# A four-layer message-passing network: node stage spread over three engines, the maximum in one reduction, the first loads reordered

## The edit

`norm` takes the inverse root as exp(-0.5 ln v) on ScalarE and one Newton step on VectorE, in place of an integer seed and three Newton steps on VectorE, and writes its output on ScalarE; while ScalarE works, `node_unit` hands out "gap" steps, at which `steps` returns, unless it was asked to finish a part (99 steps). The sums of b1 and b2 are put on TensorE as matmuls of the identity into the same accumulation; the copies of the bf16 parts and the product of `cm` with `npd` are put on ScalarE. `most` takes one reduction over all slots in place of the halving steps. The layer's first loads are issued in another order, and the wait for `pack` is moved behind the first block's adds. The same edits to the general path, which doesn't run here, are left out.

```diff
@@ -228,7 +228,7 @@
                 except StopIteration as e:
                     return e.value
 
-        def norm(V, src, width, out):
+        def norm(V, A, src, width, out):
 
             for s in (0, 1):
                 q = V(VE.bn_stats(st[:, s, :], src[:, s, 0:width]))
@@ -238,15 +238,29 @@
                 q = V(VE.bn_aggr(mv[:, s, :], st[:, s, :]))
             yield
             vwait(q)
-            q = V(VE.tensor_scalar(nwf[:, 0, :], mv[:, :, 1], LN_EPS, None, ALU.add))
+            root, half, by, shift = (nwf[:, i, :] for i in range(4))
+            q = V(VE.tensor_scalar(half, mv[:, :, 1], LN_EPS, -0.5, ALU.add, ALU.mult))
+
+            AE.wait_ge(ve_s, q)
+            q = A(AE.activation(by, half, ACT.Ln, scale=-2.0))
+            AE.wait_ge(ae_s, q)
+            q = A(AE.activation(root, by, ACT.Exp, scale=-0.5))
+            for _ in range(3):
+                yield "gap"
+            VE.wait_ge(ae_s, q)
+            for c in (0, 1):
+                q = V(VE.scalar_tensor_tensor(by[:, c:c + 1], root[:, c:c + 1], half[:, c:c + 1],
+                                              root[:, c:c + 1], ALU.mult, ALU.mult))
             yield
-            q = yield from rsqrt_steps(V, nwf[:, 0, :], nwf[:, 1, :], nwf[:, 2, :],
-                                       nwf[:, 3, :], nwi[:, 0, :], q)
             vwait(q)
+            q = V(VE.scalar_tensor_tensor(root, by, 1.5, root, ALU.add, ALU.mult))
+            yield
+            vwait(q)
+            q = V(VE.scalar_tensor_tensor(shift, mv[:, :, 0], -1.0, root, ALU.mult, ALU.mult))
+            AE.wait_ge(ve_s, q)
             for s in (0, 1):
-                q = V(VE.tensor_scalar(out[:, s, 0:width], src[:, s, 0:width], mv[:, s, 0:1],
-                                       nwf[:, 1, s:s + 1], ALU.subtract, ALU.mult))
-            yield
+                q = A(AE.activation(out[:, s, 0:width], src[:, s, 0:width], ACT.Identity,
+                                    bias=shift[:, s:s + 1], scale=root[:, s:s + 1]))
             return q
 
         def encode_edges(P, A, ctx, begin):
@@ -1271,26 +1285,24 @@
 
                 def most(d):
 
-                    n, src = S.S[d], xb[d % 2]
-                    q = max(k["over"][d], k["add"][d])
+                    vwait(max(k["over"][d], k["add"][d]))
                     if d >= 2:
                         VE.wait_ge(ae_s, k["cm"][d - 2])
-                    while n > 2:
-                        m = -(-n // 2)
-                        vwait(q)
-                        q = V(VE.tensor_tensor(mx[:, 0:64 * m], src[:, 0:64 * m],
-                                               src[:, 64 * (n - m):64 * n], ALU.max))
-                        n, src = m, mx
-                        yield
+                    q = V(VE.tensor_reduce(mx[:, 0:64], x_of(d, 0, S.S[d]).rearrange(
+                        "p (s f) -> p f s", f=64), AX.X, ALU.max))
+                    yield
                     vwait(q)
-                    q = k["topx"][d] = V(VE.scalar_tensor_tensor(
-                        top_x[:, d % 2, :], mx[:, 0:64], 0.0, mx[:, 64:128], ALU.max, ALU.max))
+                    q = k["topx"][d] = V(VE.tensor_scalar(top_x[:, d % 2, :], mx[:, 0:64], 0.0,
+                                                          None, ALU.max))
                     u, i = S.where[d]
                     AE.wait_ge(ve_s, q)
                     if u >= 2:
                         AE.wait_ge(ve_s, k["node", "den"][u - 2])
-                    k["cm"][d] = A(AE.activation(cm[:, u % 2, i, :], top_x[:, d % 2, :], ACT.Exp,
-                                                 scale=nt[:, 0:1]))
+                    q = A(AE.activation(cm[:, u % 2, i, :], top_x[:, d % 2, :], ACT.Exp,
+                                        scale=nt[:, 0:1]))
+                    AE.wait_ge(ae_s, q)
+                    k["cm"][d] = A(AE.activation(cm[:, u % 2, i, :], cm[:, u % 2, i, :],
+                                                 ACT.Identity, scale=npd[:, d:d + 1]))
 
                 def sub(d, i):
                     a, b = slices(d)[i]
@@ -1350,12 +1362,7 @@
                     vwait(V.n)
                     if u - 1 in k["node", "z"]:
                         VE.wait_ge(ae_s, k["node", "z"][u - 1])
-                    for i, d in enumerate(blocks):
-                        VE.wait_ge(ae_s, k["cm"][d])
-                        q = V(VE.tensor_scalar(cm[:, u % 2, i, :], cm[:, u % 2, i, :],
-                                               npd[:, d:d + 1], None, ALU.mult))
-                    yield
-                    vwait(q)
+                    VE.wait_ge(ae_s, k["cm"][blocks[-1]])
                     q = V(VE.tensor_tensor(D, D, cm[:, u % 2, :, :], ALU.subtract))
                     yield
                     vwait(q)
@@ -1369,7 +1376,6 @@
                     vwait(max(q, q_num))
                     q = V(VE.tensor_tensor(na[:, 3, :, :], na[:, 2, :, :], na[:, 1, :, :],
                                            ALU.mult))
-                    V(VE.tensor_tensor(h[:, u, :], h[:, u, :], b2, ALU.add))
                     yield
                     vwait(q)
                     zz = z[:, u, :].rearrange("p (s f) -> p s f", s=2)
@@ -1380,20 +1386,20 @@
                                        na[:, 0, :, :].rearrange("p s f -> p (s f)"), ident))
                     AE.wait_ge(pe_s, q)
                     q = A(AE.copy(ot[:, :], NB[:, 0:128]))
+                    PE.matmul(NA[:, 0:256], ident, b1, start=True, stop=False)
                     yield
                     PE.wait_ge(ae_s, q)
-                    q = P(PE.matmul(NA[:, 0:256], ot[:, :], w1, start=True, stop=True))
+                    q = P(PE.matmul(NA[:, 0:256], ot[:, :], w1, start=False, stop=True))
                     yield "linear1"
                     VE.wait_ge(pe_s, q)
-                    q = V(VE.tensor_tensor(hb[:, :, :].rearrange("p s c -> p (s c)"), NA[:, 0:256],
-                                           b1, ALU.add))
-                    yield
-                    vwait(q)
-                    q = yield from norm(V, hb, 128, hb)
+                    q = yield from norm(V, A, NA[:, 0:256].rearrange("p (s c) -> p s c", s=2),
+                                        128, hb)
                     yield "normed"
-                    PE.wait_ge(ve_s, q)
+                    PE.wait_ge(ae_s, q)
                     for s in (0, 1):
                         q = P(PE.transpose(NB[:, 128 * s:128 * s + 128], hb[:, s, :], ident))
+                    PE.matmul(NA[:, 0:128], ident, b2, start=True, stop=False,
+                              skip_group_check=True)
                     yield "turned"
                     AE.wait_ge(pe_s, q)
                     q = A(AE.activation(yt[:, :, :], NB[:, 0:256].rearrange(
@@ -1401,14 +1407,16 @@
                     PE.wait_ge(ae_s, q)
                     for s in (0, 1):
                         q = P(PE.matmul(NA[:, 64 * s:64 * s + 64], yt[:, s, :], w2,
-                                        start=True, stop=True))
+                                        start=False, stop=True, skip_group_check=True))
                     yield "linear2"
                     VE.wait_ge(pe_s, q)
                     q = V(VE.tensor_tensor(h[:, u, :], h[:, u, :], NA[:, 0:128], ALU.add))
                     yield
                     vwait(q)
-                    q = yield from norm(V, h[:, u, :].rearrange("p (s f) -> p s f", s=2), 64, hb)
-                    vwait(q)
+                    q = yield from norm(V, A, h[:, u, :].rearrange("p (s f) -> p s f", s=2), 64,
+                                        hb)
+                    yield "gap"
+                    VE.wait_ge(ae_s, q)
                     q = V(VE.tensor_tensor(na[:, 1, :, :], hb[:, :, 0:64],
                                            lng.rearrange("p (s f) -> p s f", s=2), ALU.mult))
                     yield
@@ -1444,15 +1452,15 @@
                     parts = zb[:, r, :, 64:160].bitcast(BF16)
                     for part in range(3):
                         to = parts[:, :, 64 * part:64 * part + 64]
-                        vwait(q)
-                        q = V(VE.tensor_copy(to, left))
+                        AE.wait_ge(ve_s, q)
+                        q = A(AE.copy(to, left))
                         if part < 2:
-                            yield
-                            vwait(q)
+                            yield "gap"
+                            VE.wait_ge(ae_s, q)
                             q = V(VE.tensor_tensor(zr[:, part, :, :], left, to, ALU.subtract))
                             left = zr[:, part, :, :]
                             yield
-                    GP.wait_ge(ve_s, q)
+                    GP.wait_ge(ae_s, q)
                     for i, d in enumerate(blocks):
                         zs_at[u] = zs_l[r](GP.indirect_dma_start(
                             T["ztab"], bass.IndirectOffsetOnAxis(ap=wri[:, d:d + 1], axis=0),
@@ -1465,20 +1473,27 @@
```

(42 more changed lines are left out.)

## The program it belongs to

```python
def genconv(h, edge_attr, src, dst, w1, b1, g1, bb1, w2, b2, t):
    msg = relu(h[src] + edge_attr) + 1e-7
    m = msg * t
    seg_max = segment_max(m, dst)
    ex = exp(m - seg_max[dst])
    alpha = ex / (segment_sum(ex, dst)[dst] + 1e-16)
    out = h + segment_sum(msg * alpha, dst)
    z = relu(layernorm(out @ w1 + b1, g1, bb1))      # 64 -> 128
    return z @ w2 + b2                               # 128 -> 64

h = relu(layernorm(x)) @ enc_node_w + enc_node_b
e = edge_attr_64 @ enc_edge_w + enc_edge_b
h = genconv(h, e, ..., t[0])
for i in (1, 2, 3):
    h = h + genconv(relu(layernorm(h, ln_g[i], ln_b[i])), e, ..., t[i])
out = x + relu(layernorm(h, ln_g[0], ln_b[0]))
```

## Where the time went without the edit

| what | before |
|---|---|
| median of three executions | 6414.08 us (6402.83 to 6424.84) |
| profiled execution, its own time | 6423.57 us |
| span of its profile | 6419.2 us |
| busy: TensorE, VectorE, ScalarE, GpSimd | 4602.5, 4836.2, 1752.9, 4408.3 us |
| granted TensorE clock, mean | 0.817 |

### Its profile

How to read it: one execution, slowest core, us unless ns; L and a number is a source line. 1 busy time by engine, 2 the same in 40 slices (tenths; PEclk the granted TensorE clock), 3 DMA queues, 4 the chain that set the end, 5 groups by cost and what they waited for, 6 DMA issues and landing times. The chain is left out here.

```text
span 6419.2 us, 112465 instructions
## 1 busy us (share of the span) xinstructions
PE 4602.5 (72%) x44676; PEld 3215.8 (50%) x44676; DVE 4836.2 (75%) x10914; ACT 1752.9 (27%) x2619; POOL 4408.3 (69%) x3850
## 2 busy tenths in 40 slices
PE   6716888999947777774777777377777746767776
PEld 5705778888834444442444444244444433444443
DVE  9432555544359999994999999489999958888887
ACT  2403778776611111110111111011111101111111
POOL 2054767775367777775777787477777747777776
PEclk8956888776668888886888888688888878888887
DMA  8962555554365455434545454445544534444442
GB/s 345 417 207 79 213 224 193 216 183 166 122 201 171 162 180 169 169 129 130 169 169 174 165 170 159 115 151 173 177 169 161 179 122 142 155 164 166 159 158 85
DMA packets 313907, 1116.65 MB, mean 174 GB/s; under 512 B 138994, under 2 KB 142244, under 8 KB 252308
## 3 DMA queue, kind: packets, MB, share of 16 engines
q1 hardware_dynamic: 163444, 839.13, 35.3%
q0 software_dynamic: 134800, 214.63, 12.7%
q10 hardware_dynamic: 15120, 55.50, 2.1%
HBM read 859.44 MB, written 249.52 MB: 173 GB/s over the span
## 5 line engine op out<-in xcount | busy, mean ns | idle before, releaser
L1228 POOL DMA_INDIRECT gb<-ztab,ovi x2704 | 3167.1, 1171 | 970.6 <-issue 824.1
L1326 PE MATMUL bank<-ep_mid,keep 128*128 128x512 f32 (+3 forms) x3474 | 1615.7, 625 | 16.4 <-DVE ep_mid L1316 16.4
L1326 PEld LDWEIGHTS bank<-ep_mid,keep 128*128 128x128 f32 x3474 | 712.4, 208 | 885.2 <-issue 820.6
L1379 PE MATMUL bank<-keep,na 128*128 128x128 f32 x100 | 47.4, 474 | 1032.1 <-DVE na L1376 1032.1
L1292 ACT ACTIVATE cm<-top_x,nt 128x64 f32<-128x64 f32 x196 | 68.2, 348 | 2571.4 <-DVE top_x L1286 2571.4
L1065 POOL DMA_INDIRECT ecell<-zpw,ptg x588 | 609.1, 1036 | 227.5 <-issue 176.2
L1243 PE MATMUL bank<-zpw,oh_mid 128*128 128x64 bf16 x21609 | 661.9, 194 | 108.9 <-DMA oh_mid<-ohd 103.1
L1243 PEld LDWEIGHTS bank<-zpw,oh_mid 128*128 128x128 bf16 x21609 | 657.8, 99 | 150.4 <-issue 139.7
L905 PE MATMUL bank<-byk,zpw 88*88 88x102 f32 (+13 forms) x4608 | 634.8, 313 | 17.1 <-DVE zpw L886 13.3
L905 PEld LDWEIGHTS bank<-byk,zpw 88*88 88x88 f32 (+13 forms) x4608 | 603.7, 215 | 23.0 <-DVE zpw L886 15.8
L1260 DVE TENSOR_TENSOR xb<-bank,xb 128x512 f32<-128x512 f32 x784 | 534.7, 685 | 92.8 <-DMA xb<-ecell 92.5
(11 more groups left out here) (222 smaller groups left out, 6600.6 us busy)
## 6 DMA issues: line engine op xcount, KB each, us to landing
oh_mid<-ohd SPq DMA_DIRECT2D x147, 1568.0 KB
oh_last<-ohd SPq DMA_DIRECT2D x49, 1568.0 KB
ea_in<-in_ea SPq DMA_DIRECT2D x101, 512.0 KB, 8.1
enc<-es_out ACTq DMA_DIRECT2D x101, 512.0 KB
gb<-ztab,ovi POOLq DMA_INDIRECT x2704
ohd<-oh_lay SPq DMA_DIRECT2D x49, 576.0 KB
xb<-ecell SPq DMA_DIRECT2D x20, 1408.0 KB
ohd<-oh_lay SPq DMA_DIRECT2D x49, 512.0 KB
```

The source lines that it names most:

```text
L1228: at["g"][d] = ga_l[d % 2](GP.indirect_dma_start(gb[d % 2][:, 64 * v:64 * v + 64], None, T["ztab"], bass.IndirectOffsetOnAxis(ap=ovi[:, i: ...
L1326: q = PE.matmul(both[d % 2][:, 0:w], ident, rows[:, 128 * (c - a):128 * (c - a) + w], start=(c == 0), stop=(c + 4 >= S.S[d]), skip_group_c ...
```

## Timing with the edit

The edit saved 1.4% of the run time.

The changed kernel takes 6326.45 us, median of seven executions; the kernel before took 6418.66 us on the same chips. The ratio is 0.9862, 95% interval 0.9847 to 0.9877: faster by 1.4%, or 88 us by the ratio, under half of what was forecast.

What follows compares the result with a forecast made beforehand. The prediction took GpSimd, with its gathers, to bound the kernel in mid-layer. From 6414 us it took 140 for gathers no longer held, 10 for small operations gone and 70 outside mid-layer: about 6195, likeliest 6200, range 6110 to 6300.

Steps and rivals of the forecast that it cites:

- VectorE's new slack: Mid-layer: ScalarE's copies add exposed waits of about a microsecond a unit, which the time freed on VectorE covers.
- 70 us: Outside mid-layer, where GpSimd waits for VectorE: 10 us a layer off the end and 7 off the start.
- a one-operand reduction doesn't hold them: Mid-layer gathers: the reduction reads one operand and doesn't hold GpSimd; 0.7 us for each of 196 blocks, 140 us.
- all of the gathers' excess, about 600 us: Mid-layer: 0.22 us times 2704 gathers, lying where VectorE runs long operations on two SBUF operands.
- The change takes some 700 us off VectorE: Halvings, 761 us, become reductions of 600 to 650; most norms and several small operations leave; mid-layer VectorE only waits longer.
- The way that the prediction gave for the other side: Strided reduction at half speed holds GpSimd, round trips stall VectorE 2 us a unit; VectorE bounds, about 6500 us; slower 0.05.
- The reordered loads: Layer's first loads in another order: they stand in front of waits for gathers and give nothing.

## Afterwards

### Why the prediction was wrong

The main cause of what was measured: the kernel is 88 us faster because the new operations free GpSimd, which sets the pace of the layers, by 222 us of gathers (1.171 to 1.089 us each), and make it wait 125 us more before its scatters (23.5 to 148.5 us inside the layers). It waits because a node unit's last copies now come behind a reduction of 5.17 us. By parts, each uncertain by about 15 us: the new node stage, with the halvings kept, took 62 us off, mostly by shorter scatters and shorter waits for them and hardly by the gathers (5.5 us). The reduction, put alone into the kernel before, added 62 us (ratio 1.0097): the gathers took 166 us less, but the waits inside rose by 157, the scatters took 37 more and the layers' ends grew by 35. The reduction on top of the node stage took 26 us off. So the reduction paid only where VectorE had been relieved first.

The step that failed is what the change was to do to GpSimd's waits. The prediction put them at nothing in mid-layer, as "VectorE's new slack" was to cover them, and at 70 us less at the layers' ends and starts. Inside the layers, starts included, they rose by 125 us and the ends by 10, 205 us away from the forecast. The gathers, forecast at 150 us less, gave 222 and made up 72 of that, small parts some more, and the time missed its forecast by 126 us. The premises under the step are taken one by one below.

**GpSimd's gathers bound the layers, and a one-operand reduction doesn't hold them: right, and larger than forecast.** The forecast was 150 us, the gathers fell by 222. The prediction also put all of the gathers' excess, about 600 us, down to VectorE's operations on two SBUF operands, and the trace before has 602 us of it there; the halvings had 193 us, where 140 was estimated. Within one reduction of 4.97 us four gathers passed at 0.94 to 0.95 us each, where before a gather that began inside a halving of 1.75 us took 1.83. With the reduction alone in the kernel before, the gathers fell by 166 us; with the halvings put back into the changed kernel they were at 1.169 us again. The Trainium skill says in SBUF — State Buffer, Who interferes with whom, that `tensor_reduce` never contends with GpSimd on this chip and that an operation with two SBUF inputs contends with a GpSimd instruction that reads SBUF. The trace agrees on both. The same section infers that a `tensor_tensor` doesn't hold the making of a DMA's descriptors; the gather of 1.83 us in place of 0.94 shows that here it does hold the instruction that issues the gather, and the measurement decides. Which part of that instruction is held, no run shows.

**"The change takes some 700 us off VectorE": wrong, and the first reason of the waits.** VectorE's busy time fell by 197 us. The node stage gave 431 (4836.2 to 4405.4 us in the kernel with the halvings), but the reductions, estimated at 600 to 650 us, took 1013.8. The estimate comes to about 1.1 us for 1000 elements; over a stride of 64 elements the reduction took 4.97 us for 2816, 1.77 us for 1000. So the maximum became 249 us dearer, not cheaper. The way that the prediction gave for the other side, 6 us a block, a held GpSimd and VectorE as the bound, had the duration nearly right (its "in place of 4" doesn't fit its own 600 to 650 us, which are 3.2 us a block). But the reduction holds no gather, and VectorE still waited 271.5 us for gathers in the changed kernel. Only the reduction put alone into the kernel before, with VectorE busy for 5086.0 us, came near its 6500: 6489 us.

**ScalarE's copies, whose exposed waits "VectorE's new slack covers": no cost of them showed, and it was the wrong thing to ask.** With the new node stage, copies on ScalarE included, and the halvings kept, GpSimd's waits inside the layers were 10.6 us, less than the 23.5 before; with the reduction and the copies left on VectorE they were 180.2, more than the 148.5 of the changed kernel. So it is the reduction that makes GpSimd wait, whichever engine copies; the copies weren't moved by themselves. What counts is when the unit's last copy is ready: GpSimd takes its work in order, and the scatter stands ahead of all later gathers. The halvings had been five or so places to hand a step out; the reduction is one, and the copies' differences wait behind it. On the same unit the last copy came 7.9 us after `over` with the reduction and 4.5 us with the halvings, and GpSimd waited 6.08 and 0.61 us. Finishing the unit before `over` took the waits inside the layers from 148.5 to 42.5 us and the time down by 59 us.

**"70 us" off the layers' ends and starts: nothing came.** The ends grew from 220.1 to 229.9 us in all, and the wait at the first scatter of each of the first three layers from 7 or 8 us to 13 to 16. With the halvings put back into the changed kernel the ends were 205.7 us and those waits 2 to 4, so the node stage alone gives 14 us at the ends and some 13 at the starts, and the reduction takes more than that away. The norms' saving is mostly spent on the way to ScalarE; the last unit of a layer, which nothing overlaps, was scattered 18.3 us after the unit before it, as in the kernel before. VectorE in order of time in the last unit of the changed kernel's second layer, at the two norms:

```profile
4030.01 0.17 DVE L242 TENSOR_SCALAR nwf<-mv 128x2 f32<-128x2 f32 x1
4031.97 0.35 DVE L252 SCALAR_TENSOR_TENSOR nwf<-nwf 128x1 f32<-128x1 f32 x2 [1.79 <-ACT nwf L247]
...
4037.10 0.17 DVE L242 TENSOR_SCALAR nwf<-mv 128x2 f32<-128x2 f32 x1
4039.05 0.35 DVE L252 SCALAR_TENSOR_TENSOR nwf<-nwf 128x1 f32<-128x1 f32 x2 [1.79 <-ACT nwf L247]
```

Each of these 1.79 us holds one load of ScalarE's table, 1.28 us, between the logarithm and the exponential; with the one before each logarithm the norms have 400. The Trainium skill has a table set with both functions (ScalarE: Activation LUTs, Table sets) and counts one load for the pair; in this kernel the trace shows one before each function. With the logarithm replaced so that no second table was needed, the last unit came 15.8 us after the one before it, not 18.3, but the time was the same within its interval (0.9855 and 0.9862), so the loads don't explain what is missing.

**The reordered loads give next to nothing: right.** The first long `over` of the third layer still waited for its gathers, 30.89 us where it was 29.70, and began 67.6 us after the layer's first gather, before 68.2. Some 3 us came between the third layer and the last.

**What is missing, 126 us from 6326 to the forecast 6200.** A reduction as short as was estimated (3.24 us, over five eighths of the slots) gave 35 us, the earlier end of the units 59, both together 89. Even with the short reduction the gathers gave 124 us of the forecast 150, and the waits inside and the ends together came out 13 us above those before, where 70 less was forecast: the estimate of the reduction alone doesn't explain the miss. One limit showed in all three runs: waits that were taken away came back in part as longer gathers (1.089 to 1.111, 1.126 and 1.130 us), 59 us for 106 with the early end and 98 for 98 with the short reduction. The traces show where these gathers are held. Those held by `sub` took 59 us more in sum with the early end; with the short reduction it was 62 us more for `sub`, 18 for `over` and 15 for `mul`, all operations on two SBUF operands. A gather that no longer falls into a wait or a long reduction falls into one of them instead.

### What to carry to other kernels

Where GpSimd's indirect DMAs set the pace, look at which operations of VectorE they begin in (in the kernel before, 1098 of the 1108 long gathers ended right after one on two SBUF operands), and weigh a replacement by its operands as well as by its length. An operation that replaces several also removes the places between them where other work was slipped in: follow what was slipped in there to the engine that waits for it, and hand it out before the long operation. Take the duration of a strided reduction from a row with that stride and engine, not from an elementwise operation of the same size.

### What the runs showed of the hardware

- A reduction over 38 to 71 values at a stride of 64 elements in SBUF took 4.27 us for 2432 elements, 4.97 us for 2816 and 7.73 us for 4544, 1.70 to 1.77 us for 1000. The reduction of `fold`, over 4 values in PSUM, took 0.68 us for 512.
- Gathers ran at 0.94 us inside reductions; a gather held by a VectorE operation on two SBUF operands ended 0.78 to 0.86 us after that operation, 1098 times in the kernel before.
- A load of ScalarE's table took 1.28 us, 400 times in the norms of the changed kernel.
- Waiting and being held trade against each other: with 98 us less of waits before the scatters, the gathers took 98 us more.
